# All attention score masks on VectorE, GAT 1 factors on ScalarE, GAT 2 masks, row terms and two residual sums on GpSimd, in a fused two-GAT and transformer kernel

## The edit

All 16 units are masked on VectorE, and the identity matmuls are gone. The GAT 1 factors are three ScalarE exponentials with a bias (VectorE makes three one-column biases and clamps one result) in place of four VectorE operations and one exponential. The row terms of GAT 2, the second half of its mask, and two residual sums move from VectorE to GpSimd. In `finish_gat2` the two sums change places. The order of stages is new on all engines, the bank assignment too, and the loop has one more round, with a stage h that only stores.

```diff
-FACTOR_LIMIT = 40.0
+FACTOR_LIMIT = math.exp(40.0)
-DVE_MASKED = (0, 1, 2, 4, 5, 6, 8, 9, 10, 12, 13, 14)
+DVE_MASKED = (0, 1, 2, 3, 4, 5, 6, 7, 8, 9, 10, 11, 12, 13, 14, 15)
 SIDE = { ...
...
-            for r in range(B + 6):
+            for r in range(B + 7):
...
 # GpSimd
+            def row_terms2(a):
+                pool.wait_ge(S["fmax2_ready"][p], count("fmax2_ready", a, T))
+                nc.gpsimd.tensor_tensor(s2[p][:, :], h2[p][:, :, 0], fmax2[p][:, :], ALU.add
+                nc.gpsimd.tensor_scalar(f2s[p][:, :], h2[p][:, :, 1], ALPHA, None, ALU.mult
+                nc.gpsimd.tensor_scalar(m2[p][:, :], s2[p][:, :], 0.0, 1.0 - ALPHA, ALU.max, ALU.mult
+                nc.gpsimd.tensor_scalar(row2[p][:, 1, :], h2[p][:, :, 0], ALPHA, None, ALU.mult
+                nc.gpsimd.tensor_scalar(s2[p][:, :], s2[p][:, :], ALPHA, None, ALU.mult
+                nc.gpsimd.tensor_tensor(m2[p][:, :], m2[p][:, :], s2[p][:, :], ALU.add
+                nc.gpsimd.tensor_tensor(m2[p][:, :], m2[p][:, :], neg_empty[:, :], ALU.add
+                nc.gpsimd.tensor_tensor(row2[p][:, 0, :], h2[p][:, :, 0], m2[p][:, :], ALU.subtract
+                nc.gpsimd.tensor_tensor(row2[p][:, 1, :], row2[p][:, 1, :], m2[p][:, :], ALU.subtract
...
+            def mask_arguments2(a, h):
+                pool.wait_ge(S["arg2_ready"][p], count("arg2_ready", a, T, 2 * h + 2))
+                nc.gpsimd.tensor_tensor(low[p][:, 2 * h:2 * h + 2, :], low[p][:, 2 * h:2 * h + 2, :],
+                                        neg_T[:, 2 * h:2 * h + 2, :], ALU.add
...
+            def residual1(b):
+                nc.gpsimd.tensor_tensor(attn[p][:, :, :], attn[p][:, :, :], xc[p][:, :, :], ALU.add
...
+            def residual3(b):
+                nc.gpsimd.tensor_tensor(attn[p][:, :, :], attn[p][:, :, :], xc[p][:, :, :], ALU.add
...
-            def one_round(a, b, c, d, e, f, g):
-                query_cols(d)
+            def one_round(a, b, c, d, e, f, g, h):
+                head_masks(c)
                 inverse_deviation(f, 1)
-                add_bias2(f)
-                inverse_deviation(g, 3)
-                keep_x1(e)
+                affine2(g)
+                residual3(g)
+                row_terms2(c)
                 affine1(f, 0)
                 low_part(d, 0)
+                affine1(f, 1)
                 low_part(d, 1)
-                affine1(f, 1)
-                head_masks(d)
-                mask_arguments2(c)
+                mask_arguments2(c, 0)
+                mask_arguments2(c, 1)
+                keep_x1(e)
+                inverse_deviation(g, 3)
+                column_masks(b)
+                add_bias2(f)
                 inverse_deviation(f, 2)
-                column_masks(b)
                 inverse_deviation(c, 0)
                 finish_gat1(b, 0)
-                affine2(f)
                 finish_gat1(b, 1)
+                residual1(e)
+                query_cols(c)
...
 # ScalarE
-                act.wait_ge(S["arg1_ready"][p], count("arg1_ready", a, 4))
-                nc.scalar.activation(fac1[p][:, :, :], arg1[p][:, :, :], ACT.Exp).then_inc(S["fac1_ready"][p], 1)
+                act.wait_ge(S["arg1_ready"][p], count("arg1_ready", a, 3))
+                for i, column, scale in ((1, 1, 1.0), (2, 1, ALPHA), (0, 0, 1.0 - ALPHA)):
+                    nc.scalar.activation(fac1[p][:, i, :], h1[p][:, :, column], ACT.Exp, scale=scale,
+                                         bias=shift1[p][:, i:i + 1]).then_inc(S["fac1_ready"][p], 1)
...
 # VectorE
-                nc.vector.tensor_scalar(g[:, 0, :], h1[p][:, :, 0], fmax1[p][:, 0:1], 1.0 - ALPHA,
-                                        ALU.add, ALU.mult).then_inc(S["arg1_ready"][p], 1)
-                nc.vector.tensor_scalar(g[:, 1, :], h1[p][:, :, 1], fmax1[p][:, 0:1], None,
-                                        ALU.subtract).then_inc(S["arg1_ready"][p], 1)
-                nc.vector.tensor_scalar(g[:, 2, :], h1[p][:, :, 1], fmax1[p][:, 0:1], ALPHA,
-                                        ALU.subtract, ALU.mult).then_inc(S["arg1_ready"][p], 1)
-                nc.vector.tensor_scalar(g[:, 0, :], g[:, 0, :], FACTOR_LIMIT, None, ALU.min
+                for i, factor in enumerate((1.0 - ALPHA, -1.0, -ALPHA)):
+                    nc.vector.tensor_scalar(shift1[p][:, i:i + 1], fmax1[p][:, 0:1], factor, None, ALU.mult
...
+            def clamp1(a):
+                dve.wait_ge(S["fac1_ready"][p], count("fac1_ready", a, 3))
+                nc.vector.tensor_scalar(fac1[p][:, 0, :], fac1[p][:, 0, :], FACTOR_LIMIT, None, ALU.min
...
-            def row_terms2(a):
-                ... six operations of 128x4
-            def mask_arguments2(a):
-                nc.vector.tensor_tensor(low[p][:, 2:4, :], low[p][:, 2:4, :], neg_T[:, 2:4, :], ALU.add
-            def residual1(b): ...
-            def residual3(b): ...
...
 # TensorE: new order. Scores of batch d before the round's end: 8 before, 6 now (d,0 to d,5);
 # hidden2 and half of project2 of batch b now lie at the end of round b, not at the start of the next.
```

More of the change, by code:

```diff
@@ L1 @@
+import math
 from contextlib import ExitStack
@@ L251, in batches @@
         def batches(r):
-            return [((r - k) // 2, (r - k) % 2, 0 <= r - k < B) for k in range(7)]
+            return [((r - k) // 2, (r - k) % 2, 0 <= r - k < B) for k in range(8)]
         def rounds(one_round):
-            for r in range(B + 6):
+            for r in range(B + 7):
                 one_round(*batches(r))
@@ L509, in affine1 @@
             @live
+            def residual1(b):
+                p = b[1]
+                pool.wait_ge(S["attn_ready"][p], count("attn_ready", b, 2))
+                pool.wait_ge(S["xc_ready"][p], count("xc_ready", b))
+                nc.gpsimd.tensor_tensor(attn[p][:, :, :], attn[p][:, :, :], xc[p][:, :, :], ALU.add
+                                        ).then_inc(S["y1_ready"][p], 1)
+            @live
+            def residual3(b):
+                p = b[1]
+                pool.wait_ge(S["y2g_ready"][p], count("y2g_ready", b))
+                pool.wait_ge(S["x1b_ready"][p], count("x1b_ready", b))
+                nc.gpsimd.tensor_tensor(attn[p][:, :, :], attn[p][:, :, :], xc[p][:, :, :], ALU.add
+                                        ).then_inc(S["y3_ready"][p], 1)
+            @live
             def affine1(b, step):
@@ L611, in relu_out2 @@
                     act.wait_ge(S["v_made"][p], count("v_made", former(a)))
+                    act.wait_ge(S["k_made"][p], count("k_made", former(a)))
+                    act.wait_ge(S["query_ready"][p], count("query_ready", former(a)))
                 nc.scalar.activation(out2[p][:, :], side("out2", a)[:, :], ACT.Relu, bias=b2c[:, 0:1]
@@ L745, in relu_hid, with one_round @@
                                      ).then_inc(S["hid_ready"][p], 1)
-            def one_round(a, b, c, d, e, f, g):
+            def one_round(a, b, c, d, e, f, g, h):
+                exp_scores(e, 2)
+                copy_h2(c, 1)
+                exp_scores(e, 3)
+                high_part(d, 0)
+                exp_scores(e, 4)
+                high_part(d, 1)
+                normalise(f, 1, 0)
+                normalise(f, 1, 1)
+                factors1(b)
+                relu_out1(a, 0)
+                exp_scores(e, 5)
+                relu_out1(a, 1)
+                copy_y1T(f)
                 exp_scores(e, 6)
                 exp_scores(e, 7)
[L750 to L766, removed]
                 low_branch2(c, 0)
                 low_branch2(c, 1)
-                keep_occupied(b)
                 low_branch2(c, 2)
                 low_branch2(c, 3)
+                relu_hid(f)
+                exp_scores(e, 8)
+                exp_scores(e, 9)
+                copy_h1(a, 0)
+                exp_att2(c, 0)
+                copy_h1(a, 1)
+                exp_att2(c, 1)
+                exp_scores(e, 10)
+                copy_v(d)
+                exp_scores(e, 11)
+                take_group(e, 0)
                 normalise(g, 3, 0)
                 exp_scores(e, 12)
[L774 to L777, removed]
+                keep_occupied(b)
+                positive2(c, 0)
                 exp_scores(e, 13)
[L779 to L783, removed]
                 positive2(c, 1)
@@ L1009, in finish_gat2 @@
                                                    flat(pos2[p]), ALU.add, ALU.add
-                                                   ).then_inc(S["sum2b_ready"][p], 1)
+                                                   ).then_inc(S["sum2_ready"][p], 1)
+                elif step == 1:
+                    dve.wait_ge(S["w2_ready"][p], count("w2_ready", a))
+                    dve.wait_ge(S["sum2_ready"][p], count("sum2_ready", a))
+                    nc.vector.tensor_tensor(pos2[p], pos2[p], neg2[p], ALU.add).then_inc(S["sum2b_ready"][p], 1)
                 else:
@@ L1186, in one_round @@
                 arguments2(c, 2)
+                load_range(d)
```

(161 more changed lines are left out.)

217 lines of the change are left out of this document (78 added, 139 removed), and 8 rows, old and new, of the table SIDE.

## The computation

```python
def _gat(inp, adj_mask, W, a):                 # GAT 1 without a mask, GAT 2 with adj
    h = inp @ W
    f1, f2 = h @ a[:F_, 0], h @ a[F_:, 0]
    e = leaky_relu(f1[:, :, None] + f2[:, None, :], 0.2)
    if adj_mask is not None:
        e = where(adj_mask > 0, e, NEG_INF)
    return elu(softmax(e, axis=2) @ h)

out = relu(x @ mlp1_w + mlp1_b)                # (16, 512, 256)
out = elu(_gat(relu(out), None, W_fc, a_fc)) + out
out = relu(out @ mlp2_w + mlp2_b)              # (16, 512, 128)
out = relu(elu(_gat(relu(out), adj, W_hand, a_hand)) + out)
x1 = layernorm(x + out)
q, k, v = split(x1 @ w_qkv)                    # 8 heads of 16
s = where(adj > 0, q @ k.T / 4, -1e9)
y = layernorm(x1 + softmax(s) @ v) * g1 + b1_
y = layernorm(y + relu(y @ w1 + b1) @ w2 + b2) * g2 + b2_
out = layernorm(x1 + y)
```

## Where the time went without the edit

| | before |
|---|---|
| median of 3 runs | 877.37 us (872.51 to 877.46) |
| profiled execution | 872.57 us, span 870.8 us, mean granted clock 0.964 |
| PE busy | 760.8 us, 87% |
| DVE busy | 738.8 us, 85% |
| ACT busy | 660.5 us, 76% |
| POOL busy | 361.2 us, 41% |
| chain that ended last | PE 64%, DVE 22%, issue 6%, ACT 4%, POOL 1% |

### Its profile

The page is one execution under the profiler, slowest core; times in us unless marked ns, Lnnn a source line. Parts: engine busy times, 40 slices in busy tenths (PEclk is TensorE's granted clock), DMA queues, the critical chain, the costliest instruction groups (busy, mean ns, idle before and its releaser), DMA issues.

```text
span 870.8 us, 13374 instructions
## 1 busy us (share of the span) xinstructions
PE 760.8 (87%) x4291; PEld 459.3 (53%) x4291; DVE 738.8 (85%) x1683; ACT 660.5 (76%) x1123; POOL 361.2 (41%) x454
## 2 busy tenths in 40 slices
PE   5758699999999899989999899989999998988752
PEld 2537475647465565647465564646474564643221
DVE  5555779889898999999898999899998999998851
ACT  2244478778889797888888797888888896989862
POOL 9212322243525253443525253443526153535353
PEclk9898999999999999999999999999999999999985
DMA  6000303030302112030302111030302021022100
GB/s 232 12 2 13 85 12 87 14 85 1 97 14 73 38 41 70 13 86 13 97 13 74 38 51 60 14 85 26 85 13 75 25 67 31 17 70 55 32 12 25
DMA packets 36630, 42.54 MB, mean 49 GB/s; under 512 B 4160, under 2 KB 29888, under 8 KB 36288
## 3 DMA queue, kind: packets, MB, share of 16 engines
q1 hardware_dynamic: 35696, 40.39, 15.8%
q10 hardware_dynamic: 848, 1.11, 0.4%
HBM read 12.13 MB, written 4.19 MB: 19 GB/s over the span
## 4 chain that ended last, share of the span: by engine, by line
PE 64%; DVE 22%; issue 6%; ACT 4%; DMA 1%; POOL 1%; SPq 0%; DVEq 0%; ACTq 0%; POOLq 0%
PE side L1315 12%; PE sc L1437 10%; PE oacc L1458 9%; PE side L1370 7%; PE side L1244 7%; DVE probs L1086 7%; PE side L1292 5%; DVE low L948 4%; PE side L1333 3%; PE side L1393 3%; PE side L1282 3%; PE sc L1435 2%; PE side L1346 2%; DVE arg L873 2%; DVE arg L869 1%
## 5 line engine op out<-in xcount | busy, mean ns | idle before, releaser
L1086 DVE TENSOR_TENSOR probs<-sc,neg_heads 128x1024 f32<-128x1024 f32 x192 | 228.6, 1212 | 4.9 <-PE oacc L1458 4.0
L694 ACT ACTIVATE probs<-probs 128x1024 f32<-128x1024 f32 x192 | 198.3, 1050 | 16.8 <-DVE probs L1086 16.6
L1437 PE MATMUL sc<-Qs,Ks 99*128 99x512 bf16 x512 | 156.3, 381 | 35.3 <-DVE probs L1086 32.0
L1458 PE MATMUL oacc<-probs,v 128*32 128x512 f32 x1024 | 131.7, 610 | 0.3 <-ACT probs L694 0.2
L465 POOL TENSOR_SCALAR var<-mv 128x4 f32<-128x4 f32 x64 | 16.0, 250 | 264.5 <-DVE mv L1062 261.7
L1315 PE MATMUL side<-h,att 128*128 128x257 f32 x512 | 120.3, 383 | 1.1 <-DVE att L887 1.1
L1315 PEld LDWEIGHTS side<-h,att 128*128 128x128 f32 x512 | 94.7, 190 | 26.4 <-ACT pos L642 8.6
L1437 PEld LDWEIGHTS sc<-Qs,Ks 99*128 99x128 bf16 x512 | 45.3, 98 | 114.6 <-issue 47.5
L1292 PE MATMUL side<-Wfc,out 128*128 128x258 f32 x256 | 70.8, 413 | 6.0 <-ACT low L626 4.6
L472 POOL TENSOR_TENSOR rstd<-var,minus_half 128x4 f32<-128x4 f32 x64 | 66.4, 1038 | 0.0
L456 POOL TENSOR_TENSOR low<-low,neg_T 128x1024 f32<-128x1024 f32 x16 | 34.1, 2133 | 76.6 <-DVE low L948 76.6
(11 more groups left out here) (151 smaller groups left out, 1524.9 us busy)
## 6 DMA issues: line engine op xcount, KB each, us to landing
Qs<-att SPq DMA_DIRECT2D x96, 128.0 KB, 2.4
Ks<-att SPq DMA_DIRECT2D x96, 128.0 KB, 2.4
xT<-in_x_cols_dram SPq DMA_DIRECT2D x16, 256.0 KB, 2.8
x_nat<-in_x_dram SPq DMA_DIRECT2D x16, 256.0 KB, 2.6
out_dram<-y1n SPq DMA_DIRECT2D x16, 256.0 KB, 2.0
probs<-in_adj_rows_dram SPq DMA_DIRECT2D x1, 1024.0 KB, 8.7
probs<-in_adj_cols_dram SPq DMA_DIRECT2D x1, 1024.0 KB, 10.4
probs<-in_attention_rows_dram ACTq DMA_DIRECT2D x1, 384.0 KB, 5.5
```

Of the source, the lines that this page charges most:

```text
L694: nc.scalar.activation(probs[:, unit % 2, s, :, :], src, ACT.Exp, scale=SCALE).then_inc(S["probs_ready"][p], 1)
L1086: nc.vector.tensor_tensor(probs[:, unit % 2, s, :, :], sc[k % 2][:, :, :], neg_heads[:, 2 * jp:2 * jp + 2, :], ALU.add).then_inc(S["masked ...
L1437: last = nc.tensor.matmul(sc[k % 2][:, i, :], Ks[p][:, g * GH + s, j * P:(j + 1) * P], Qs[p][:, g * GH + s, :], start=(k in DVE_MASKED), s ...
L1458: last = nc.tensor.matmul(oacc[s * STRIP:(s + 1) * STRIP, :], v[p][:, 2 * jp + i, g, s, :], probs[:, unit % 2, s, i, :], start=(jp == 0 an ...
```

## Forecast, written ahead of the run

TensorE and VectorE were taken to bound the kernel together, both near full. A saving of 2.2 us a round, 16 times, is 35 us: 877 - 35 = 842 us, range 824 to 866 us.

## Timing with the edit

The kernel now needs 5.3% less time.

The kernel after takes 828.56 us (median of 4 runs, 827.98 to 830.79), before 876.16 us; the ratio is 0.947 with a 95% interval of 0.943 to 0.950. The profiled span went from 870.8 to 826.6 us.

The account below looks back on a forecast made before the run.

Parts of the forecast that it names:

- the mask change costs, and the rest pays for it: Score masks: per batch TensorE loses eight mask matmuls, 1.7 us; VectorE gains four masks, 4.8 us, and loses 8.2 us elsewhere.
- the slow argument operations were slow only beside GpSimd: GAT 1 arguments on VectorE: means of 1.16 to 1.31 us beside GpSimd tensor operations, 0.22 us without one running.
- VectorE's net relief of 2.8 us a round: VectorE per round: four masks add 4.8 us, removed operations save 8.2 us, four tiny operations return 0.6 us.
- way to the other side: GpSimd row terms become a serial chain, delaying VectorE and TensorE: 3 us a round, 890 us; slower by over 1%, chance 0.06.
- 2.2 us a round saved: Steady round: 1.7 us saved where TensorE leads, some of 2.8 us where VectorE leads; taken as 2.2 us.
- Sixteen such rounds: Whole pipeline: the 2.2 us saving counted 16 times, 35 us; one more round only stores.

## Review

### Why the prediction was right, and what it mis-sized

The forecast was 842 us with a range of 824 to 866, and 828.6 was measured. The kernel became faster by 47.6 us instead of 35.

**The main cause.** VectorE was relieved of small work, in an order that keeps it and TensorE from waiting: a round went from 48.6 to 44.8 us, VectorE's busy time from 45.1 to 43.1 and its idle time from 3.6 to 1.7. It takes both halves, as the kernels with all 16 masks on VectorE show:

| all 16 masks on VectorE | order of before | new order |
|---|---|---|
| nothing else moved | 916.1 us | 895.6 us |
| factors on ScalarE; row terms, mask half and residual sums on GpSimd | 936.3 us (911.5 with the row terms earlier) | 828.6 us (the kernel after) |

The order gains 20.5 us without the moves and 108 us (83 against the better of the two old-like orders) with them. The moves gain 67.0 us in the new order, and in the old one they lose 20.2 us or gain 4.6. In the new order the time falls with VectorE's busy time, step by step:

| in the new order, 16 masks | time | round | VectorE busy | idle |
|---|---|---|---|---|
| nothing else moved | 895.6 us | 49.6 us | 47.2 us | 2.4 us |
| and the GAT 1 factors on ScalarE | 872.1 us | 47.8 us | 45.9 us | 1.9 us |
| and row terms, mask half, residual sums on GpSimd (the kernel after) | 828.6 us | 44.8 us | 43.1 us | 1.7 us |

The moves to GpSimd are worth 43.5 us and the factors 23.5 us in that order; a part of the factors' share may be TensorE's clock, whose mean grant was 0.98 in the first row's rounds and 1.00 in the others'. The same work with the old order (stages that had to move placed where their inputs come free) took 936.3 us, and 911.5 us with the row terms earlier on GpSimd: VectorE was busy no longer, 42.3 and 43.0 us a round, but it idled 10.7 and 6.9 us. Against the kernel before, which has four masks on TensorE, neither half is a gain by itself: the new order with the masks only is 2.5% slower, the moves in the two old-like orders that were tried 7.0% and 4.2% slower.

**That the mask change costs, and the rest pays for it: right.** The forecast put four more masks at 4.8 us of VectorE a round against 1.7 us off TensorE. With only the masks moved, in the old order, the kernel took 916.1 us, 40 us more than before, and VectorE went from 45.1 to 48.9 us a round.

**That the slow argument operations were slow only beside GpSimd: right.** Before, these 128x4 operations took 1.16 to 1.31 us on average. In the new order two of the three took 0.22 to 0.23 us and the third 1.15 us, with one GpSimd operation beside it. With only the masks moved, in the old order, all three took 0.22 to 0.23 us, but three operations of the row terms, 0.16 us before, took 1.08 to 1.19. So such waiting isn't a price of the arguments, and an order decides which operation pays it: in the kernel after it is a cast. The Trainium skill, page "SBUF — State Buffer", section "SBUF: two separate sides", says that VectorE and GpSimd share a pair of ports under an exclusive lock: of a GpSimd operation and a VectorE operation in a 2-port mode (or with two SBUF inputs, if the GpSimd operation reads SBUF) the one that starts first has the pair for its whole instruction, and the other waits. No run here shows ports or modes, but the times agree with that rule: 1.15 us of VectorE beside 1.16 us of GpSimd that started 0.04 us earlier, and a cast of 0.41 us that started 0.15 us ahead of the GpSimd operation, with one of 1.50 us behind it.

**VectorE's net relief of 2.8 us a round: too large, 2.0 was measured.** The sum took the removed operations at their full price, 3.7 us for the three arguments, and priced no operation that stays. One of them now waits beside GpSimd: of two casts from SBUF to SBUF, 0.42 us each before, the second mostly takes 1.50 us, 1.1 us a round. With the moves given back they took 0.43 us on average. GpSimd's added work, 20.7 to 27.5 us a round, isn't enough to explain it: with the same work on GpSimd in the old order the casts took 0.42 us, and the operation that the cast waits for was on GpSimd already. It is the new place of both. The forecast named this kind of loss only as its way to the other side; it was real and a third of what it would have needed.

**2.2 us a round saved: too small, 3.8 was measured.** This is the term that missed. It was bounded by the saved work, 1.7 to 2.8 us, as if idle time stayed as it was. Idle time per round fell from 3.6 to 1.7 us on VectorE and from 2.6 to 0.7 on TensorE. The forecast read the crossing to VectorE on the chain but didn't price what removing it gives: behind the 3.6 us of GAT 1 arguments TensorE had waited 1.85 us for a score mask, and the arguments became 0.27 us. The order also gave TensorE other work during VectorE's stretch of the chain, where it was idle for 2.7 us before and for 0.6 after. How much of the idle time is the order's and how much the shorter block's isn't separated.

**Sixteen such rounds: too many.** From the first GAT 1 maximum to the last, 15 intervals, 694.0 us became 643.5, 3.4 us each, since the filling rounds save less. The part before the first shrank by 11.0 us and the part behind the last grew by 17.3 us, because that stage now lies early in its round and the pipeline is one round longer. Together that makes the span's 44.2 us. The two size errors, 3.8 for 2.2 and 16 full rounds, partly cancelled: sixteen rounds of 3.8 us off the 876 us measured before would have made 815 us, below the stated range. That the forecast came within 14 us is in part luck.

**The way to the other side, row terms as a serial chain on GpSimd behind other work: it doesn't happen in the order of the change, and does in the old one.** In the new order the row terms stand before those affine steps that multiply by g1 and add b1, and take 2.0 us from the first to the last, beside two VectorE masks. In the old order, behind an affine step and the two low parts, GpSimd's stretch on the chain was 5.5 us, TensorE waited 3.2 us a round for it, and moving them ahead alone took 24.8 us off the kernel.

**What stays open.** The kernel before with the new order alone, without the masks, wasn't measured. TensorE's 1.7 us of mask matmuls was not isolated. With four masks put back on TensorE in the new order the kernel took 958.4 us, but TensorE waited for ScalarE to free score buffers, and VectorE idled 14.4 us a round, so that run measures the wait and not the matmuls.

### What to carry to other kernels

When two engines are both over 90% busy in a fixed order, price a change as busy time plus idle time of each, and read from the chain which idle time it removes; work moved without a new order can turn into waits larger than itself (here 936 us against 829 with the same work). When moving work to GpSimd, look at which VectorE operations between SBUF tiles will run beside it, and add their waiting; a new order can shift that waiting to an operation that nobody touched. A unit's path sets when its buffer comes free, so what looks like a swap of 1.7 us for 4.85 us between engines may mainly change a release time.

### What was not expected of the hardware

- A wait beside GpSimd shows up as busy time and not as idle: a VectorE cast of 128x512 to bf16 is recorded with 0.42 us alone and 1.50 us behind a GpSimd operation, a 128x4 operation with 0.23 and 1.15 us. A mean duration in a profile can therefore be mostly waiting, or mix two kinds, as the cast's mean of 925 ns does.
- GpSimd does the nine 128x4 operations of the row terms in 2.0 us, 0.20 to 0.24 us each. VectorE did them as six of 0.16 us in 0.8 us. The move costs GpSimd little, but the result is ready 1.2 us later.
- In the score masks, which read PSUM and SBUF, nothing of this showed: they took 1212 ns before and 1213 after, with a third more work on GpSimd.
- Where TensorE waited 3.2 us a round for the row terms, its clock was granted at the lower level (0.50 of full, 1.2 GHz) for 6.8 us from within one such wait on. Eight transposes there took 1.94 us, against 1.04 us in the kernel before at the full clock. So such a wait can cost more than its own length.
